# A GNN chain on one core: node maxima by a reversed scan, and a pass handed over by single groups

### What does this kernel compute?

```python
def gat_conv(x, src, dst, edge_attr, W, att_src, att_dst, W_edge, att_edge, bias):
    ... # self loops with the mean edge attribute are appended
    h = (x @ W).reshape(n, HEADS, C)                 # 4 heads of 32
    a_src = (h * att_src).sum(-1)
    a_dst = (h * att_dst).sum(-1)
    a_edge = (e * att_edge).sum(-1)
    alpha = leaky_relu(a_src[src] + a_dst[dst] + a_edge, 0.2)
    m = stop_gradient(segment_max(alpha, dst, n))
    alpha = exp(alpha - m[dst])
    s = segment_sum(alpha, dst, n)
    alpha = alpha / (s[dst] + 1e-16)
    out = segment_sum(alpha[:, :, None] * h[src], dst, n)
    return out.reshape(n, H) + bias
```

### What was edited?

Node maxima. The scatter to the nodes' first edges now carries the destination's score and the loop's score, neither of which needs the maximum, and stands ahead of the tile gathers. After the forward scan of the maxima a second scan runs from each partition's last edge to its first (`pen_next`, `across_back`), so that every edge holds its node's maximum; the gather of node maxima and two DRAM tables go. The sums of the weights replace the first four columns of `fillw`, and one gather of 8 wide, after the last tile, brings sums and maxima for the nodes. The pass. VectorE waits for four items instead of eight before it makes one-hot columns, and weighs one group behind them instead of two; ScalarE waits for the store of one slot instead of all four before it issues a group's load. The columns `pT` lie in the place of `run` instead of `edge`.

```diff
-ZMAX_AT = (316, 292)
-SEG_AFTER, PROB_AFTER, SSEG_AFTER = 8, 60, 60
+PROB_AT = 296
...
-        zmax, sseg, ploop, rs = (gat[:, 4 * i * BUCKETS:4 * (i + 1) * BUCKETS] for i in range(4))
+        seg8, (ploop, rs) = gat[:, 0:8 * BUCKETS], (gat[:, 4 * i * BUCKETS:4 * (i + 1) * BUCKETS] for i in (2, 3))
...
+        pen_next = big[:, 6 * SLOT + 1:6 * SLOT + 1 + RUN]
+        pen_still, pen_until = (big[:, 7000 + i * RUN:7000 + (i + 1) * RUN] for i in range(2))
...
+            load(small[0:P - 1, 40:42].bitcast(I32), io["dst_ext"][RUN:P * RUN].rearrange("(p j) -> p j", j=RUN)[:, 0:2],
+                 "ends_in")
...
-                pool.wait_ge(S("table_out"), 16 + 32 * (g + 1))
-                at = ZMAX_AT[g]
-                gather_tiles(g, 0, at)
-                pool.wait_ge(S("runmax_out"), 16 * (g + 1))
-                node_gather(zmax, run4_d[2 * g], "zmax_rows", 4)
-                gather_tiles(g, at, at + SEG_AFTER)
-                at += SEG_AFTER
                 pool.wait_ge(S("am"), 2 * g + 1)
                 pool.wait_ge(S("seg_zeroed"), 16)
                 for b in range(BUCKETS):
                     pool.indirect_dma_start(
                         seg_d, bass.IndirectOffsetOnAxis(start_i[:, b:b + 1], 0), am[:, b * 8:(b + 1) * 8], None,
                         bounds_check=EP - 1, oob_is_err=False).then_inc(S("seg_out"), 16)
-                gather_tiles(g, at, at + PROB_AFTER)
-                at += PROB_AFTER
+                pool.wait_ge(S("table_out"), 16 + 32 * (g + 1))
+                gather_tiles(g, 0, PROB_AT)
                 pool.wait_ge(S("p_out"), 16 * (g + 1))
                 for c in range(IBLK):
                     gather(prob_rows[:, c * 512:(c + 1) * 512], p_d[g].rearrange("(t e) h -> t (e h)", e=P),
                            item_i[:, IBLK + c:IBLK + c + 1], "prob_rows")
-                gather_tiles(g, at, at + SSEG_AFTER)
-                at += SSEG_AFTER
-                pool.wait_ge(S("runsum_out"), 16 * (g + 1))
-                node_gather(sseg, run4_d[2 * g + 1], "sseg_rows", 4)
-                gather_tiles(g, at, TQUADS * GROUP)
+                gather_tiles(g, PROB_AT, TQUADS * GROUP)
+                pool.wait_ge(S("run8_out"), 16 * (g + 2))
+                node_gather(seg8, run8_d, "seg_rows", 8)
...
+            def small_turn_back(n):
+                pe.wait_ge(S("scan_last"), n)
+                for i in range(2):
+                    last = pe.transpose(side[0:4, i * P:(i + 1) * P], small[:, 32 + 4 * i:36 + 4 * i], ident)
+                last.then_inc(S("scan_lastT"), 1)
+                pe.wait_ge(S("scan_carry"), n)
+                pe.transpose(side[:, 256:260], carry[0:4, 1:P + 1], ident[0:4, 0:4]).then_inc(S("scan_carryT"), 1)
...
-                small_turn(2 + 3 * g, 4)
-                small_turn(3 + 3 * g, 8)
-                small_turn(4 + 3 * g, 4)
+                small_turn(2 + 4 * g, 8)
+                small_turn(3 + 4 * g, 4)
+                small_turn_back(4 + 4 * g)
+                small_turn(5 + 4 * g, 4)
...
+                act.wait_ge(S("seg_out"), 16 * BUCKETS * (g + 1))
+                act.wait_ge(S("run8_out"), 16 * (g + 1))
+                act.dma_start(fillw, seg_d.rearrange("(p j) h -> p (j h)", p=P)).then_inc(S("fill_in"), 16)
...
-                act.wait_ge(S("runmax"), g + 1)
-                act.dma_start(run4_d[2 * g].rearrange("(p j) h -> p (j h)", p=P), run).then_inc(S("runmax_out"), 16)
-                act.wait_ge(S("am"), 2 * g + 2)
-                nc.scalar.activation(ploop, ploop, ACT.Exp).then_inc(S("ploop"), 1)
-                act.wait_ge(S("seg_out"), 16 * BUCKETS * (g + 1))
-                act.wait_ge(S("run8_out"), 16)
-                act.dma_start(fillw, seg_d.rearrange("(p j) h -> p (j h)", p=P)).then_inc(S("scan_in"), 16)
                 act.wait_ge(S("alpha"), g + 1)
                 nc.scalar.activation(z, z, ACT.Exp).then_inc(S("prob"), 1)
                 act.wait_ge(S("prob"), g + 1)
                 act.dma_start(p_d[g].rearrange("(p j) h -> p (j h)", p=P), z).then_inc(S("p_out"), 16)
-                act.wait_ge(S("runsum"), g + 1)
-                act.dma_start(run4_d[2 * g + 1].rearrange("(p j) h -> p (j h)", p=P), run).then_inc(S("runsum_out"), 16)
+                act.wait_ge(S("run8"), 3 + g)
+                act.dma_start(run8_d.rearrange("(p j) h -> p (j h)", p=P), fillw).then_inc(S("run8_out"), 16)
...
-                    for slot in range(4):
-                        hold(act, S(f"tile_out{slot}"), tiles_done(slot))
+                    hold(act, S(f"tile_out{q}"), tiles_done)
...
-                        load_rows(i, q, lambda slot: i * 16 + tiles_out(g, slot, 1 if slot <= q else 0))
+                        load_rows(i, q, i * 16 + tiles_out(g, q, 1))
...
+                act.wait_ge(S("am"), 2 * g + 2)
+                nc.scalar.activation(ploop, ploop, ACT.Exp).then_inc(S("ploop"), 1)
...
-                    if g % 2 == 0:
-                        hold(dve, S("item_done"), i * RING + (m * ITEMS_RUN + g * GROUP + HALF))
+                    hold(dve, S("item_done"), i * RING + (m * ITEMS_RUN + g * GROUP + GROUP))
...
-                parts = [(heads, 0), (weigh, 2)]
+                parts = [(heads, 0), (weigh, 1)]
...
+            def across_back(dst):
+                scans[0] += 1
+                n = scans[0]
+                link(vec.memset(carry[:, P:P + 1], -BIG))
+                link(vec.tensor_copy(small[:, 36:40], pen_until[:, 0:1].to_broadcast([P, 4])))
+                vec.tensor_copy(small[:, 32:36], dst[:, 0, 0:4]).then_inc(S("scan_last"), 1)
+                dve.wait_ge(S("scan_lastT"), n)
+                until = hot[0:4, 2 * P:3 * P]
+                link(vec.tensor_copy(until, side[0:4, P:2 * P]))
+                vec.tensor_tensor_scan(carry[0:4, 0:P][:, ::-1], until[:, ::-1], side[0:4, 0:P][:, ::-1],
+                                       -BIG, ALU.add, ALU.max).then_inc(S("scan_carry"), 1)
+                dve.wait_ge(S("scan_carryT"), n)
+                link(vec.tensor_copy(carry_in[:, 0:4], side[:, 256:260]))
+                for h in range(4):
+                    last = vec.scalar_tensor_tensor(dst[:, :, h], pen_until, carry_in[:, h:h + 1], dst[:, :, h],
+                                                    ALU.add, ALU.max)
+                return last
...
-                find_sources(g, asrc)
-                dve.wait_ge(S("scan_in"), 32 * g + 16)
-                link(vec.tensor_tensor(z_v, z_v, ae_v[:, :, 4 * g:4 * g + 4], ALU.add))
-                link(vec.tensor_scalar(pen_keep, keep[:], 1.0, BIG, ALU.subtract, ALU.mult))
-                link(vec.tensor_scalar(pen_still, still[:], 1.0, BIG, ALU.subtract, ALU.mult))
-                for h in range(4):
-                    last = vec.tensor_tensor_scan(run_v[:, :, h], pen_keep, z_v[:, :, h], -BIG, ALU.add, ALU.max)
-                link(last)
-                across(run_v, 4, True, ALU.add, ALU.max, -BIG).then_inc(S("runmax"), 1)
-                zm, pl, sg, amv = cut(zmax, 4), cut(ploop, 4), cut(sseg, 4), cut(am, 8)
-                link(vec.tensor_scalar(cnt, has, 1.0, BIG, ALU.subtract, ALU.mult))
+                pl, amv, seg = cut(ploop, 4), cut(am, 8), cut(seg8, 8)
+                sg, zm = seg[:, :, 0:4], seg[:, :, 4:8]
                 if g == 0:
                     dve.wait_ge(S("aeloop_rows"), 16 * BUCKETS)
                     link(vec.tensor_tensor(cut(aeloop8, 8), cut(aeloop8, 8), wide(invdeg, 8), ALU.mult))
                     link(vec.tensor_tensor(cut(aeloop8, 8), cut(aeloop8, 8), wide(has, 8), ALU.mult))
-                dve.wait_ge(S("zmax_rows"), 16 * BUCKETS * (g + 1))
-                link(vec.tensor_tensor(zm, zm, wide(has, 4), ALU.mult))
-                link(vec.tensor_tensor(zm, zm, wide(cnt, 4), ALU.add))
-                link(vec.tensor_tensor(pl, asrc, aloop, ALU.add))
-                link(vec.tensor_tensor(zm, zm, pl, ALU.max))
-                link(vec.tensor_tensor(zm, zm, adst, ALU.add))
-                link(vec.tensor_tensor(pl, pl, adst, ALU.add))
-                link(vec.tensor_copy(amv[:, :, 0:4], adst))
-                vec.scalar_tensor_tensor(amv[:, :, 4:8], zm, 0.2, zm, ALU.mult, ALU.max).then_inc(S("am"), 1)
-                dve.wait_ge(S("am"), 2 * g + 1)
+                link(vec.tensor_tensor(amv[:, :, 4:8], asrc, aloop, ALU.add))
+                link(vec.tensor_tensor(pl, amv[:, :, 4:8], adst, ALU.add))
                 link(vec.scalar_tensor_tensor(pl, pl, 0.2, pl, ALU.mult, ALU.max))
-                vec.tensor_tensor(pl, pl, amv[:, :, 4:8], ALU.subtract).then_inc(S("am"), 1)
-                dve.wait_ge(S("scan_in"), 32 * (g + 1))
+                vec.tensor_copy(amv[:, :, 0:4], adst).then_inc(S("am"), 1)
+                find_sources(g, asrc)
+                link(vec.tensor_scalar(pen_keep, keep[:], 1.0, BIG, ALU.subtract, ALU.mult))
+                link(vec.tensor_scalar(pen_still, still[:], 1.0, BIG, ALU.subtract, ALU.mult))
```

(59 more changed lines are left out.)

### What does the profiler show before the change?

How to read it: one execution, slowest core, us unless ns; L and a number is a source line. 1 busy time by engine, 2 the same in 40 slices (tenths; PEclk the granted TensorE clock), 3 DMA queues, 4 the chain that set the end, 5 groups by cost and what they waited for, 6 DMA issues and landing times.

```text
span 5328.9 us, 95246 instructions
## 1 busy us (share of the span) xinstructions
PE 3521.8 (66%) x22609; PEld 2666.3 (50%) x22610; DVE 3030.7 (57%) x7006; ACT 963.9 (18%) x1878; POOL 2831.8 (53%) x2908
## 2 busy tenths in 40 slices
PE   0666699999799999999665500666655530366655
PEld 0555445555577777776455500555555530355544
DVE  4999601111588888887559814444447972444434
ACT  0344400010244444443112100000002110000001
POOL 2000142000477777775137777777735777777770
PEclk9899899999899999999776655666666665556566
DMA  2200011000222222221225534566734552566661
GB/s 57 27 0 0 12 53 52 1 1 13 86 74 75 74 76 76 75 77 48 78 52 109 115 99 133 154 189 193 195 94 84 107 124 86 171 165 189 194 177 48
DMA packets 562065, 484.59 MB, mean 91 GB/s; under 512 B 192481, under 2 KB 468841, under 8 KB 559260
## 3 DMA queue, kind: packets, MB, share of 16 engines
q0 software_dynamic: 86864, 172.48, 13.6%
q1 hardware_dynamic: 395884, 172.96, 12.3%
q10 hardware_dynamic: 79200, 137.73, 8.4%
HBM read 337.28 MB, written 145.62 MB: 91 GB/s over the span
## 4 chain that ended last, share of the span: by engine, by line
PE 37%; POOL 31%; issue 15%; DVE 7%; DMA 3%; SPq 2%; ACT 1%; DVEq 1%; POOLq 0%; ACTq 0%; PEldq 0%
POOL mem L592 28%; PE ps L825 9%; PE ps L989 6%; PE ps L815 3%; PE ps L972 3%; PE ps L1025 3%; PE ps L1014 3%; POOL gat L592 2%; PE ps L711 2%; DVE rings L1512 1%; PE ps L740 1%; PE ps L746 1%; SPq L485 1%; PE ps L1007 1%; PE ps L734 1%
## 5 line engine op out<-in xcount | busy, mean ns | idle before, releaser
L592 POOL DMA_INDIRECT mem<-tab,srcI x1616 | 1641.7, 1016 | 690.6 <-issue 487.1
L785 PE MATMUL ps<-rings 128*128 128x128 f32 x3328 | 778.0, 406 | 450.1 <-DVE rings L1599 381.6
L592 POOL DMA_INDIRECT rings<-tab,srcI x832 | 848.4, 1020 | 303.7 <-issue 248.7
L785 PEld LDWEIGHTS ps<-rings 128*128 128x128 f32 x3328 | 668.6, 298 | 559.5 <-issue 559.2
L1584 DVE TENSOR_TENSOR rings<-iota,dloc 128x512 f32<-128x512 f32 x624 | 428.4, 687 | 656.4 <-PE ps L785 648.1
L825 PE MATMUL ps<-mem 128*128 128x512 fp8e4 (+1 forms) x2450 | 485.6, 361 | 24.3 <-ACT mem L1201 15.4
L815 PE MATMUL ps<-rings,mem 128*128 128x128 bf16 x4160 | 312.2, 234 | 163.3 <-DVE rings L1512 126.0
L989 PE MATMUL ps<-mem,rings 128*128 128x256 f32 x1664 | 413.9, 392 | 0.4 <-DVE mem L1735 0.4
L815 PEld LDWEIGHTS ps<-rings,mem 128*128 128x128 bf16 x4160 | 263.1, 105 | 212.4 <-DVE rings L1512 194.6
L825 PEld LDWEIGHTS ps<-mem 128*128 128x128 bf16 x2450 | 227.6, 99 | 277.6 <-issue 21.9
L614 POOL CAST mem<-mem 128x208 bf16<-128x208 f32 (+2 forms) x54 | 23.9, 443 | 641.0 <-issue 489.5
(11 more groups left out here) (309 smaller groups left out, 5354.4 us busy)
## 6 DMA issues: line engine op xcount, KB each, us to landing
rows_d<-mem SPq DMA_DIRECT2D x404, 256.0 KB
rings<-rows_d ACTq DMA_DIRECT2D x376, 256.0 KB
mem<-tab,srcI POOLq DMA_INDIRECT x1616
mem<-ea_d SPq DMA_DIRECT2D x188, 90.0 KB
rings<-tab,srcI POOLq DMA_INDIRECT x832
rings<-rows_d ACTq DMA_DIRECT2D x160, 64.0 KB
run<-mem ACTq DMA_DIRECT2D x4, 1612.0 KB, 6.7
mem<-seg_d ACTq DMA_DIRECT2D x2, 3224.0 KB, 11.5
```

The costliest lines, as they stand in the source:

```text
L592: pool.indirect_dma_start(dst, None, table, bass.IndirectOffsetOnAxis(index, 0)).then_inc(S(sem), 16)
L785: return pe.matmul(ps[:, bass.ds(place, P)], hot[:, u * P:(u + 1) * P], rows[:, u * P:(u + 1) * P], start=False, stop=False, skip_group_ch ...
```

### How fast was the old version?

| | before |
|---|---|
| median of 3 runs | 5330.72 us (5322.05 to 5334.33) |
| profiled execution | 5330.72 us, span 5328.9 us |
| mean granted TensorE clock | 0.775 |
| PE, DVE, ACT busy | 3521.8 us (66%), 3030.7 us (57%), 963.9 us (18%) |
| POOL busy | 2831.8 us (53%), 2908 instructions |
| chain that ended last, by engine | PE 37%, POOL 31%, issue 15%, DVE 7%, DMA 3% |

### What happened to the run time?

The edit saved 1.2% of the run time.

The changed kernel takes 5262.56 us (median of 4 runs, 5257.97 to 5265.79) against 5329.6 us for the kernel before beside it: ratio 0.9875, 95% interval 0.9858 to 0.9892, a gain of 67 us. The forecast was 5220 us, a gain of 110 us, with a range from 5190 to 5262 us. The profiled execution took 5257.97 us, its span is 5256.1 us, 72.8 us less than the span before.

The account below looks back on a forecast made before the run. POOL's instructions ahead of the pass's end were taken to bound each attention layer; 33 + 12 + 21 - 10 = 56 us saved per layer, 112 in two, gave likeliest 5220 us, between 5190 and 5262.

Parts of the forecast that it names:

- POOL sets the length of both attention layers: First attention layer: POOL holds the chain of waits first to last, 60.8% in indirect tile gathers, 26.4% in gaps between them.
- 25 gathers of maxima out, 33 us per layer: POOL in each attention layer: taking out the 25 gathers of node maxima saves 33 us.
- The scatters ahead of the tiles save 12 us: Layer's front: 25 scatters, 32 us, start before the table lands; 12 us are hidden, so tiles start 20 us late.
- The gathers of the sums at the very end save 21 us: Layer's end: 25 gathers moved from the middle cost 12 us more after the last tile, 33 less before it.
- POOL would wait about 18 us for the probabilities, less 8 us of stalls that go: 10 us lost per layer: Before the probabilities: maxima, reversed scan and exponential take about 68 us after the terms; POOL arrives at 3155, they at 3173.
- The single-group handover gives nothing more, for the pass keeps up at its old pace: TensorE and VectorE pass: waits like 3.06 us go, but starting 140 us earlier it keeps up anyway; priced at nothing.

### Why was the prediction wrong in its size and right in its sign?

The main cause of the measured 67 us is POOL, which carries out the indirect DMAs of an attention layer one after the other, all through the layer: the change takes 25 of 890 away and moves 50 to where they cost less (25 scatters into a wait at the front, 25 gathers behind the last tile). With 25 gathers put back into each layer of the changed kernel the gain was gone (ratio 0.9994 against 0.9875, which is 63 us). With the gathers of the sums moved from behind the last tile into the middle 39 us of it were gone (0.9948). And it would have been larger by about 20 us without the single-group handover: with the old handover put back the changed kernel took 5248.09 us, ratio 0.9831. That is a gain of 90 us, which would have lain inside the forecast range; the measured time missed the range's upper end, 5262 us, by less than 1 us.

In what follows, "behind a8" counts from the moment at which VectorE has the node scores and a layer starts.

- *POOL sets the length of both attention layers.* Right. It holds the chain from the scatters to the last gather in the changed kernel too.
- *25 gathers of maxima out, 33 us per layer.* Right: 31.2 us, at 1.248 us each.
- *The scatters ahead of the tiles save 12 us, since POOL would otherwise wait for the table.* 12.6 and 13.2 us by the two traces. No run changed this alone.
- *The gathers of the sums at the very end save 21 us.* Right: 38.0 us passed from the last tile's gather to the operation behind the pass instead of 28.0, but the last tile came some 34 us earlier for it: with them moved back to the middle it came 34 us later, and a layer took 21 us more.
- *POOL would wait about 18 us for the probabilities, less 8 us of stalls that go: 10 us lost per layer.* Too small: 16 us in the first layer and 20 in the second. What holds POOL here is when the probabilities are ready. The way to them from the terms (the scores that the gathered rows bring) was forecast well, 66.6 us against 68. But the terms came 382.9 us behind a8, 26.4 us later than before where 20 were forecast: eight scans over all edges now run beside the gathers that bring the terms, and these gathers lost 10.0 us instead of 1.8. The seven gathers of probabilities lost another 3.2 us. That POOL waited 7.2 us and not 18 is no gain: it came to this point 442 us behind a8 and not 426, held up by the scans and then by six VectorE operations of 3.52 us in a row, one gather for each, where before there were three. Stalls ahead of that wait cost nothing of their own: with the old handover put back POOL came to the second layer's probabilities 6 us earlier, waited 16.6 us, and had them no earlier. Without the three new operations the probabilities came 9 us earlier in each layer.
- *The single-group handover gives nothing more, for the pass keeps up at its old pace.* This is the step that failed. That the pass keeps up at its old pace is true: with the old handover put back it ended 11.7 us before the gathers of sums were in. But the handover was priced only where it acts, in the pass, and not for what its new rhythm does to the engine that sets the end. VectorE issues its two operations per group in twos instead of fours, in 192 and 196 bursts per pass instead of 133 and 132, and the pass's 512 gathers take 679.6 and 681.4 us; with the old handover they take 673.6 and 667.1 us. The whole price is some 20 us: 18 us in the layers' traces with the old handover back (23 us by the ratios), 18.6 us with VectorE's part of it alone back (ratio 0.9829), and 19.5 us (22 us in the times, ratio 1.0042) the other way round, with the new handover alone in the old kernel.

What POOL loses in the tile gathers beside the pass, above 1.248 us each, goes by the handover in all traces: 27.9 and 30.1 us per layer in the kernel before, and 34.6, 28.1, 31.9 and 31.1 us in the changed kernel with the old one; 40.6 and 42.4 us in the changed kernel, and 38.5 and 40.2 us in the old kernel with the new one. That VectorE's part of the handover makes the cost was shown by the runs. Why twos cost more than fours is an argument from the traces: a burst mostly delays one gather, by up to 0.5 us, whether it is long or short, on average by 0.23 us for two operations and by 0.28 to 0.32 us for four.

In numbers per layer: forecast 33 + 12 + 21 - 10 = 56 us; the first layer had 31 + 13 + 23 - 16 - 13 = 38 us (37.1 from end to end), the second 31 + 13 + 22 - 20 - 13 = 33 us. The last 13 are the stalls in the pass that had been put at nothing; by the runs some 10 of them are the handover's, and for the remaining 3 no run gives the reason. So of the 42 us that the two layers fell short of the forecast sum, the handover made some 20 and the late probabilities some 17.

### What carries over to other kernels?

Where one engine issues all through a stage, count its instructions and ask two things of each: can it stand in a wait at the front, or in the drain at the back. Speeding up a follower that already keeps up gained nothing here and cost some 20 us: look at how it rearranges the follower's operations against the engine in front. And price vector operations by what they do to the neighbour's instructions beside them, not only by the moment at which their own result is ready: what they delay ahead of a wait is free, what they delay on the way to the awaited result is paid in full.

### What did the runs show of the hardware?

- A gather issued by POOL takes 0.94 us, with 0.30 us to the next. Beside a VectorE operation of 3.52 us on two float32 tensors of 128x3224 in SBUF it takes 3.24 or 3.25 us, one gather for each operation. Beside scans over 128x806 it takes 1.42 to 1.46 us, nine gathers in a row, and beside the pass's operations of 0.69 us up to 1.46 us. The Trainium skill ("SBUF — State Buffer", section "Who interferes with whom") says that a VectorE operation with two SBUF inputs contends with GpSimd's reads, with which these rows agree. The same section of the Trainium skill infers that such a `tensor_tensor` does not hold up the making of descriptors. Here the indirect DMA instruction as a whole is held up, 3.25 us instead of 0.94 us; whether at the reading of its offsets or at the making of its descriptors no run tells.
- The cost of such meetings depends on how the same operations are bunched: 416 operations of the same length in a layer's pass cost POOL 41 and 42 us in twos (679.6 less 512 times 1.248 in the first layer) and 28 to 35 us in fours.
- From 3400 to 3500 us of the span TensorE's mean granted clock was 0.78 with single groups (338 matmuls, 62.75 us busy) and 0.59 with the old handover (269 matmuls, 64.60 us busy); from 3700 to 3800 us, once the pass waited for rows, it was 0.50 and 0.52, at or close to the lower of its two levels, 1.2 GHz. It moved nothing at the end of the layer, where VectorE waited 14.1 and 11.7 us for POOL's gathers.
